# One key block for both query halves per step in a fused attention and expert layer

### Which function is being tuned?

```python
def attn(x, W_qkv, b_qkv, W_out, b_out, rel_bias):
    q, k, v = split(x @ W_qkv + b_qkv)                 # 16 heads of 8
    scores = einsum('bihd,bjhd->bhij', q, k) / sqrt(8)
    rel = clip(i - j + 128, 0, 256)                    # bias constant beyond 128 tokens
    scores = scores + rel_bias[rel]
    return softmax(scores) @ v @ W_out + b_out

def moe(x, Wg, W1, b1, W2, b2, W3, b3):
    topv, topi = top_k(x @ Wg.T, 2)
    w = softmax(topv)
    h = silu(x @ W1[e].T + b1[e]) * (x @ W2[e].T + b2[e])
    return sum_over_the_two(w * (h @ W3[e].T + b3[e]))

out = x + attn(layernorm(x)) + moe(layernorm(x))
```

### What was edited?

In iterations 1 to 6 a step now takes one key block and both query halves; iterations 0 and 7 keep the old division. So one bank of a step is near the diagonal in steps 0 to 2 (the first half's) and 5 to 7 (the second half's), and both in steps 3 and 4. TensorE makes the first half's bank first in every step; ScalarE reads a bank without near blocks first and near banks after it, always 512 columns at a time in these iterations. Both halves' sums over the keys now end in step 7 and are read in the two steps after. The queries have two buffers and are loaded for a whole iteration. The tiles of the experts go into steps 16 to 56 without 29 and 45. The scatter of tokens is spread otherwise over steps 5 to 12, GpSimd multiplies the two halves of the hidden layer before the tanh is there, and the clearing of unused rows is gone, since the scores now use the 78 rows that hold data.

```diff
-MOE_FIRST = 18
+DRAIN = 2
+TILE_STEPS = [s for s in range(16, 57) if s not in (29, 45)]
+KROWS = FAR_B_ROW + PARTS
+def units(s):
+    it, g = s // GROUPS, s % GROUPS
+    if 0 < it < ITERS - 1:
+        return [(0, g), (1, g)]
+    return [(g // PAIRS, 2 * (g % PAIRS)), (g // PAIRS, 2 * (g % PAIRS) + 1)]
+def near_order(s):
+    sizes = near_in(s)
+    return [x for x in sorted(range(2), key=lambda x: sizes[x]) if sizes[x]]
+def scores_order(s):
+    return [0, 1]
+def exp_order(s):
+    near = near_order(s)
+    return [x for x in range(2) if x not in near] + near
...
-        q_aug = sb("q_aug", [P, HG, SEQ], BF16)
+        q_aug = sb("q_aug", [P, 2, HG, SEQ], BF16)
-        o_tok = sb("o_tok", [P, CHUNK // 32, 32])
+        o_tok = sb("o_tok", [P, HALVES, CHUNK // 32, 32])
... # GpSimd, the hidden layer of a tile
+                pool.wait_ge(gv_saved, m + 1)
+                pool.tensor_tensor(gated[:, r, :], first, second, ALU.mult).then_inc(hid_chain, 1)
                 pool.wait_ge(tanh_ready, m + 1)
-                pool.tensor_tensor(gated[:, r, :], tanh_g[:, r, :], first, ALU.mult).then_inc(hid_chain, 1)
+                pool.tensor_tensor(tanh_g[:, r, :], tanh_g[:, r, :], gated[:, r, :], ALU.mult).then_inc(hid_chain, 1)
... # ScalarE
-                        for j2 in range(2):
-                            if near_bank(g, j2):
-                                act.wait_ge(near_added, it * NEAR_BANKS + near_before(g, h, j2) + 1)
+                        for x in exp_order(s):
+                            if x in near:
+                                act.wait_ge(near_added, near_count(s, h, x))
                             else:
-                                act.wait_ge(scores_ready, n + j2 + 1)
+                                act.wait_ge(scores_ready, scores_count(s, h, x))
... # VectorE
+                for x in near_order(s):
+                    c, j = units(s)[x]
+                    lo, hi = near_blocks(c, j)
+                    dve.wait_ge(scores_ready, scores_count(s, h, x))
... # TensorE
-                    for j2 in range(2):
-                        if not (first == 2 and h < 2):
-                            pe.wait_ge(probs_ready, it * BANKS + (g * HG + h) * 2 + j2 - 3)
-                        j = 2 * jp + j2
+                    for x in scores_order(s):
+                        if h >= 2:
+                            pe.wait_ge(probs_ready, exp_count(s, h - 2, x))
+                        elif s > 0:
+                            pe.wait_ge(probs_ready, exp_count(s - 1, h + 2, x))
+                        c, j = units(s)[x]
```

More of the change, by code:

```diff
@@ L102 @@
 assert GROUPS % RING == 0 and HALVES == 2
-assert MOE_FIRST + ETILES + DRAIN < ITERS * GROUPS - PAIRS
+assert len(TILE_STEPS) == ETILES and TILE_STEPS[-1] + DRAIN < ITERS * GROUPS - PAIRS - 1
 def far_is_delta(j, c):
@@ L119, in near_parts, with near_blocks, near_in, scores_count @@
     return out
[L122 to L133, removed]
-NEAR_GROUPS = [g for g in range(GROUPS) if near_parts(g // PAIRS, g % PAIRS)]
[L137 to L149, removed]
+NEAR_GROUPS = [g for g in range(GROUPS) if near_parts(g // PAIRS, g % PAIRS)]
+def units(s):
[3 more added lines that the diff above has]
+    return [(g // PAIRS, 2 * (g % PAIRS)), (g // PAIRS, 2 * (g % PAIRS) + 1)]
+def near_blocks(c, j):
+    return max(j - 1, 4 * c), min(j + 2, 4 * c + 4)
+def near_in(s):
+    return [max(0, hi - lo) for lo, hi in (near_blocks(c, j) for c, j in units(s))]
+def near_order(s):
[6 more added lines that the diff above has]
+    return [x for x in range(2) if x not in near] + near
+def scores_count(s, h, x):
+    return (s * HG + h) * 2 + scores_order(s).index(x) + 1
+def exp_count(s, h, x):
+    return (s * HG + h) * 2 + exp_order(s).index(x) + 1
+def near_count(s, h, x):
+    return sum(len(near_order(s2)) for s2 in range(s)) * HG + h * len(near_order(s)) + near_order(s).index(x) + 1
+def last_group(it, c):
+    for s in range(it * GROUPS, (it + 1) * GROUPS):
+        if (c, BLOCKS - 1) in units(s):
+            return s, units(s).index((c, BLOCKS - 1))
+SAVE_STEP = {(it, c): last_group(it, c)[0] + (1 if last_group(it, c)[1] == 0 else 2) for it in range(ITERS) for c in range(HALVES)}
+def tile_of(it, g, lag=0):
+    s = it * GROUPS + g - lag
+    return TILE_STEPS.index(s) if s in TILE_STEPS else None
 def layer_kernel(nc, x, w_qkv, b_qk, b_v, w_out, b_out, consts, rel_t, wg_t, w12_t, w3_t, b123, out):
@@ L319, in layer_kernel @@
         hot_ready, b12_ready, b12_saved = sem("hot_ready"), sem("b12_ready"), sem("b12_saved")
-        zeros_ready, slots_clear, scattered = sem("zeros_ready"), sem("slots_clear"), sem("scattered")
+        zeros_ready, slots_clear = sem("zeros_ready"), sem("slots_clear")
+        scattered = [sem(f"scattered{i}") for i in range(3)]
         gen_toep_loaded, gen_reloaded = sem("gen_toep_loaded"), sem("gen_reloaded")
@@ L328, in layer_kernel @@
         q_loaded = [sem(f"q_loaded{i}") for i in range(HALVES)]
+        q_next = [sem(f"q_next{i}") for i in range(2)]
         v_placed = sem("v_placed")
@@ L333, in layer_kernel @@
         tok_loaded = [sem(f"tok_loaded{i}") for i in range(2)]
-        w3_loaded = [sem(f"w3_loaded{i}") for i in range(RING)]
+        w3_loaded = [sem(f"w3_loaded{i}") for i in range(W3S)]
         w12_loaded = [sem(f"w12_loaded{i}") for i in range(RING)]
@@ L363, in _, with load_far @@
                          const_dram[:, 0:CHUNK].broadcast_to([BATCH * HEADS * PARTS * HALVES, CHUNK])).then_inc(shift_stored, 16)
[L364 to L369, removed]
+            ones_src = bass.AP(const_dram.tensor, CHUNK, [[0, PARTS], [0, HG * HALVES], [1, CHUNK]])
+            sp.dma_start(k_aug[SHIFT_ROW:SHIFT_ROW + PARTS, :, :].rearrange("r h (c t) -> r (h c) t", c=HALVES), ones_src).then_inc(rows_loaded, 16)
+            def load_far(buf, done):
+                sp.dma_start(q_aug[FAR_A_ROW:FAR_A_ROW + PARTS, buf, :, :].rearrange("r h (c t) -> r (h c) t", c=HALVES), ones_src).then_inc(done, 16)
+                src = bass.AP(const_dram.tensor, 0, [[0, PARTS], [0, HG], [1, SEQ]])
+                sp.dma_start(q_aug[FAR_B_ROW:FAR_B_ROW + PARTS, buf, :, :], src).then_inc(done, 16)
+            load_far(0, rows_loaded)
             sp.wait_ge(ext_ready, 1)
@@ L409, in load_q, with load_next_q @@
                         r0 = (a * PARTS + a2) * DK
-                        sp.dma_start(q_aug[r0:r0 + DK, :, cols], src).then_inc(done[c], 16)
-                sp.dma_start(q_aug[SHIFT_ROW:SHIFT_ROW + PARTS, :, cols],
+                        sp.dma_start(q_aug[r0:r0 + DK, 0, :, cols], src).then_inc(done[c], 16)
+                sp.dma_start(q_aug[SHIFT_ROW:SHIFT_ROW + PARTS, 0, :, cols],
                              shift_dram[ds(b * HEADS + hg * HG, HG), :, cols].rearrange("h r t -> r h t")).then_inc(done[c], 16)
+            def load_next_q(it):
+                b, hg, buf = it // NHG, it % NHG, it % 2
+                for a in range(PARTS):
+                    src = parts_dram[0, a, :, hg * HG:(hg + 1) * HG, b * SEQ:(b + 1) * SEQ]
+                    for a2 in range(PARTS):
+                        r0 = (a * PARTS + a2) * DK
+                        sp.dma_start(q_aug[r0:r0 + DK, buf, :, :], src).then_inc(q_next[buf], 16)
+                h0 = b * HEADS + hg * HG
+                sp.dma_start(q_aug[SHIFT_ROW:SHIFT_ROW + PARTS, buf, :, :],
+                             shift_dram[h0:h0 + HG, :, :].rearrange("h r t -> r h t")).then_inc(q_next[buf], 16)
             store_parts(0)
@@ L475, in next_rows @@
             def next_rows(it, g):
[L477 to L485, removed]
+                s = it * GROUPS + g
+                if g == 0:
+                    if it > 0:
+                        sp.wait_ge(scores_ready, s * 2 * HG)
+                    else:
+                        load_far(1, rows_next)
+                    load_next_q(it + 1)
+                for half in range(HALVES):
+                    if g == max(s2 % GROUPS for s2 in range(it * GROUPS, (it + 1) * GROUPS) if any(j // PAIRS == half for c, j in units(s2))):
+                        sp.wait_ge(scores_ready, (s + 1) * 2 * HG)
+                        load_k(it + 1, half)
             def load_tokens(n):
@@ L501, in load_tokens, with load_weights @@
                              rows[:, D:XCOLS].rearrange("(t p) c -> p t c", p=P)).then_inc(done, 16)
-            def load_weights(m, r):
+            def load_weights(m):
+                r = m % RING
                 e = sp.value_load(expert_i[0:1, ds(m, 1)], min_val=0, max_val=EXPERTS - 1)
                 sp.dma_start(w12_ring[:, r, :], w12_t[ds(e, 1), :, :].rearrange("e p f -> (e p) f")).then_inc(w12_loaded[r], 16)
-                if going(m, W3S):
+                if m >= W3S:
                     sp.wait_ge(y_done, m - W3S + 1)
-                sp.dma_start(w3_ring[:, m % W3S, :, :], w3_t[:, ds(e, 1), :, :].rearrange("p e f d -> p (e f) d")).then_inc(w3_loaded[r], 16)
```

(139 more changed lines are left out.)

153 lines of the change are left out of this document (74 added, 79 removed).

### What does the profiler show before the change?

The page is one execution under the profiler, slowest core; times in us unless marked ns, Lnnn a source line. Parts: engine busy times, 40 slices in busy tenths (PEclk is TensorE's granted clock), DMA queues, the critical chain, the costliest instruction groups (busy, mean ns, idle before and its releaser), DMA issues.

```text
span 347.4 us, 13369 instructions
## 1 busy us (share of the span) xinstructions
PE 328.3 (95%) x5363; PEld 171.8 (49%) x5363; DVE 236.7 (68%) x655; ACT 298.9 (86%) x530; POOL 218.4 (63%) x260
## 2 busy tenths in 40 slices
PE   5988999999999999999999999999998999999995
PEld 5567433322322355555665555555554656543333
DVE  7998769685088528983499538983598637990483
ACT  1867797899899999999999989999898989998980
POOL 8446900776773166977888787878776697972000
PEclk9999999999999999999999999999999999999999
DMA  7386899941356636766585946765676645232222
GB/s 172 75 269 142 278 182 268 278 135 54 90 152 162 114 88 168 145 172 109 137 155 104 220 100 157 144 168 105 143 153 148 128 97 136 54 52 61 74 62 60
DMA packets 75930, 47.86 MB, mean 138 GB/s; under 512 B 31206, under 2 KB 70310, under 8 KB 75851
## 3 DMA queue, kind: packets, MB, share of 16 engines
q1 hardware_dynamic: 68315, 41.65, 47.3%
q0 software_dynamic: 6640, 4.69, 10.1%
q10 hardware_dynamic: 912, 0.66, 1.0%
HBM read 34.15 MB, written 13.02 MB: 136 GB/s over the span
## 4 chain that ended last, share of the span: by engine, by line
PE 39%; DVE 16%; DMA 14%; ACT 13%; POOL 9%; issue 6%; SPq 1%; ACTq 0%; POOLq 0%; DVEq 0%
PE ps L1404 14%; PE ps L1326 14%; DMA sum_dram<-ytok,meta 13%; ACT probs L801 12%; PE ps L1350 5%; DVE ps L976 4%; POOL sum_dram L663 4%; PE ps L1364 2%; POOL gated L681 2%; POOL gated L679 2%; PE ps L1228 2%; DVE xn_row L864 2%; POOL hid L686 2%; DVE probs L921 1%; PE ps L1383 1%
## 5 line engine op out<-in xcount | busy, mean ns | idle before, releaser
L801 ACT ACTIVATE probs<-ps 128x512 f32<-128x512 f32 x384 | 201.9, 609 | 18.9 <-DVE ps L976 14.1
L1404 PE MATMUL ps<-q_aug,k_aug 128*32 128x512 bf16 x2048 | 160.9, 381 | 5.7 <-issue 0.9
L1326 PE MATMUL ps<-probs,v_aug 128*32 128x512 f32 x1024 | 132.8, 592 | 0.7 <-ACT probs L801 0.7
L1404 PEld LDWEIGHTS ps<-q_aug,k_aug 128*32 128x32 bf16 x2048 | 53.0, 95 | 117.3 <-ACT probs L801 75.7
L976 DVE SCALAR_TENSOR_TENSOR ps<-ps,ndelta,toep 128x256 f32<-128x256 f32 (+2 forms) x160 | 74.4, 513 | 38.8 <-PE ps L1404 37.7
L663 POOL DMA_INDIRECT sum_dram<-ytok,meta x39 | 61.9, 1587 | 34.5 <-DMA sum_dram<-ytok,meta 26.8
L976 DVE SCALAR_TENSOR_TENSOR ps<-ps,toep 128x384 f32<-128x384 f32 (+2 forms) x160 | 64.4, 449 | 20.8 <-PE ps L1404 20.3
L805 ACT ACTIVATE probs<-ps 128x1024 f32<-128x1024 f32 x64 | 63.5, 1029 | 8.4 <-PE ps L1404 8.4
L679 POOL TENSOR_TENSOR gated<-room,gv_sb 128x256 f32<-128x256 f32 x39 | 47.2, 1211 | 7.8 <-ACT room L809 7.8
L651 POOL DMA_INDIRECT xslot_dram<-xn_row,slot x32 | 31.1, 972 | 26.1 <-DVE wtop L963 16.9
L1326 PEld LDWEIGHTS ps<-probs,v_aug 128*32 128x32 f32 x1024 | 32.9, 110 | 20.4 <-ACT probs L801 1.6
(11 more groups left out here) (140 smaller groups left out, 216.4 us busy)
## 6 DMA issues: line engine op xcount, KB each, us to landing
w_ring<-in_w_t SPq DMA_DIRECT2D x39, 256.0 KB, 2.9
w_ring<-in_w_t SPq DMA_DIRECT2D x39, 128.0 KB, 3.0
q_aug<-parts_dram SPq DMA_DIRECT2D x144, 32.0 KB
k_aug<-parts_dram SPq DMA_DIRECT2D x48, 96.0 KB
toep<-ext_dram SPq DMA_DIRECT2D x4, 768.0 KB, 6.7
parts_dram<-room SPq DMA_DIRECT2D x8, 384.0 KB, 3.7
xslot_dram<-free_row SPq DMA_DIRECT2D x1, 2535.0 KB, 16.7
room<-xslot_dram SPq DMA_DIRECT2D x36, 64.0 KB
```

The costliest lines, as they stand in the source:

```text
L801: act.activation(p[:, j2 * CHUNK:(j2 + 1) * CHUNK], ps[:, 2 * (h % 2) + j2, :], ACT.Exp, scale=QSCALE).then_inc(probs_ready, 1)
L1326: last = mm(ps[32 * h:32 * h + VROW, PV_BANKS[c], :], v_aug[:, b * BLOCKS + j, at:at + VROW], probs[:, (g % 2) * HG + h, j2 * CHUNK:(j2 + ...
L1404: last = mm(ps[strip:strip + 32, 2 * (h % 2) + j2, :], k_aug[:, h, j * P + strip:j * P + strip + 32], q_aug[:, h, c * CHUNK:(c + 1) * CHUN ...
```

### How long did it take before?

| | |
|---|---|
| median of 3 runs | 348.97 us (348.02 to 349.4) |
| profiled execution, its own time | 349.18 us |
| its span in the profile | 347.4 us |
| busy: TensorE, ScalarE, VectorE, GpSimd | 328.3, 298.9, 236.7, 218.4 us |
| granted TensorE clock | 1.00 throughout |

### What did the forecast say?

TensorE was taken to bound steps with a tile, ScalarE those without. Gains of 2.5 us and 1 us gave 349.0 - 3.5 = 345.5, rounded up to 345.8 us, range 342.5 to 349.2.

### What happened to the run time?

The kernel now needs 1.5% more time.

| | before | after |
|---|---|---|
| median | 348.50 us (4 runs, 347.33 to 349.4) | 355.79 us (4 runs, 352.69 to 359.35) |
| ratio, 95% interval | | 1.0146 [1.0087, 1.0206] |
| profiled execution, its own time | 349.18 us | 352.69 us |
| its span | 347.4 us | 350.9 us |
| mean granted TensorE clock | 1.000 | 0.995 (profiled), 0.984 to 0.995 (all four) |

The kernel got slower by about 1.5%. The ratio leaves out the run of 359.35 us, which lay over 1.5% above the fastest; the median of all four still holds it. The profiled execution was the fastest of the four, so its trace shows the loss at its smallest.

The account below looks back on a forecast made before the run.

Parts of the forecast that it names:

- TensorE's 4.82 us is the floor of a step with a tile: Steps with an expert tile: TensorE bounds them at 4.82 us each, and the change takes no work from it.
- The excess above the floor: Tile steps: 38 steps of 4.91 us between tanh instructions, against 4.82 us, 3.5 us in all, mostly put on VectorE.
- even shares of the bias: VectorE in tile steps: one near bank a step levels its bias work, counted on to save 2.5 us.
- ScalarE idles less in the steps without a tile: Steps 8 to 15, 29 and 45: 0.1 us less ScalarE idle time each, 1 us in all.
- Moving the tiles, with two empty steps, is neutral, and so is the rest: Tiles starting at step 16 with two holes, and the prologue: claimed to cost and gain nothing.
- The strongest way to the other side: Steps 0 to 2: bank made first but read last holds TensorE 0.3 us in 18 steps; 351 us, slower 0.13.

### Why was the prediction wrong?

The forecast was 345.8 us (342.5 to 349.2); measured were 355.79 us, 1.5% slower than before by the ratio.

**The main cause** is that GpSimd hands the hidden layers of the tiles to TensorE too late, because it waits for its own sums into DRAM, and the new query load makes these waits longer. The change loads the next iteration's queries in one burst of ten transfers, twice as large as before, at the start of an iteration. GpSimd may not start the sum of a tile's results before the last one has landed, and the hidden layer stands behind the sum in its order. The four sums issued beside a burst landed 6.9, 6.1, 5.3 and 6.8 us after their issue, against a median of 3.9 us. In the fastest run TensorE then waited for hidden layers for 1.04 us right behind a burst, and for 0.89 and 2.17 us behind the two steps without a tile. Ahead of the longest of these waits another sum took 6.0 us to land with no queries loaded beside it, so the burst is only a part of that one. After it the granted clock fell to 0.50 for a while, by estimate 1.7 us more.

With the queries loaded in two halves, and nothing else undone, the kernel took 349.78 us, 1.0031 of before. With the sums going in turn to two DRAM tensors, so that GpSimd didn't wait for the last landing, it took 347.03 us, 0.9942 of before, without one such wait; that kernel leaves out adding the second tensor to the output.

Point by point:

- *TensorE's 4.82 us is the floor of a step with a tile.* Right: steps without a wait take 4.80 to 4.84 us after the change.
- *The excess above the floor, put at 3.5 us in 38 steps, is mostly VectorE's, and even shares of the bias take 2.5 us of it away.* This step failed already in the trace of before: 2.6 of 3.4 us of excess lay in three steps in which TensorE waited, twice for the hidden layer from GpSimd (1.26 and 0.47 us) and once for weights (0.23 us). The other 35 steps held 0.8 us together, and a stretch of steps without such a wait took 4.83 us a step before the change and 4.84 us after it, so even shares had little to take. The waits for the hidden layer came from GpSimd's sums into DRAM: on the page of before the chain that ended last spends 13% of the span on landings of these sums. The kernel with two sum tensors gained 0.6%, some 2.0 us, about what the three waits of before amount to (1.96 us); what the even shares gave apart from that no run shows. With the old division of the work and the rest of the change the kernel took 358.37 us; its interval (1.018 to 1.0316) overlaps that of the whole change (1.0087 to 1.0206), so a gain by the key blocks isn't shown.
- *ScalarE idles less in the steps without a tile, 1 us in ten of them.* It didn't come: from the first score product of step 8 to that of step 16, eight of these ten steps, TensorE's timeline has 33.97 us before (72.77 to 106.74) and 33.99 us after (72.78 to 106.77), though the last forty exponentials of this stretch run without a gap, 4.03 us for eight.
- *Moving the tiles, with two empty steps, is neutral, and so is the rest.* This step failed by most, for it made the loss. The forecast had no term for GpSimd, whose cycle of one sum and one hidden layer was 4.1 to 6.7 us per tile before the change, beside TensorE's 4.82 us: a second bottleneck, which by these figures catches up by at most 0.7 us a step once it is late. The query load was part of the diff and was given no price, and neither was the value bias of the second sequence, 3.2 to 3.8 us of GpSimd's time, which moved in among the tiles; in the kernel without empty steps and in that with the halved query load a stall of 1.5 to 1.7 us follows it. Moving only the bias back changed nothing measurable (353.19 us, ratio 1.0150). The empty steps aren't neutral either: with the tiles in steps 18 to 56 without a gap the kernel took 362.47 us. That fits their giving GpSimd time to catch up, at the price of a stall at each of them when it is late.
- *The strongest way to the other side: the bank made first and read last holds TensorE, 351 us.* The direction was hit, the mechanism wasn't: a tile's second matrix products start 4.82 to 4.83 us apart through steps 0 to 2 of an iteration without a wait, and undoing the key blocks made nothing faster.

Still open: the halving made the burst both smaller and moved it to other steps, and no run tells the two apart. What delayed the sum of 6.0 us, which had no queries beside it, is not shown. Nor is why the time of the changed kernel differs so much from run to run (352.69 to 359.35 us), as only one of its runs left a trace.

### What carries over to other kernels?

Before pricing a change on the busiest engine, look for a second chain whose period is as long: here one sum after another into DRAM, 4.1 to 6.7 us, beside TensorE's 4.82 us. The page of before showed it, as the chain that ended last spends 13% of the span on landings of these sums, though GpSimd was busy for only 63% of the span. Whatever speeds the first engine up or delays the second then shows as a stall, so a diff's transfers and its moved work on "free" engines need a price of their own. Before crediting an engine with the excess of a mean period, look at which steps hold it: here three of 38 held 2.6 of 3.4 us. What helped here was to load the queries in two halves (1.0031 of before against 1.0146). A second target in turn for the sums took all the waits away (347.03 us), but the cost of adding the two targets up was left out and not measured.

### What did the runs show of the hardware?

- A sum of 128 rows into DRAM landed 3.9 us after its issue in the median, and 5.3 to 6.9 us after it beside the four bursts of ten loads; with two sums under way one took 8.7 us.
- Right after a stretch with TensorE busy for 0.34 of 2 us its granted clock fell from 1.00 to 0.50. Ahead of that stretch TensorE had been fully busy. The Trainium skill (TensorE: Matmul & The Clock Gate, What's actually happening) says that the throttled level is the default state and activity releases it; the return to 1.00 once the products ran again agrees.
- A releaser in the profile can be a neighbour in time: GpSimd's wait of 3.54 us was put down to a VectorE instruction that wrote the next tile's result.
